# New issue orders for all five engines of a one-core ViT block

## The edit

Every list of calls is replaced by another of the same calls: the same instructions on the same engines with the same semaphores and buffers, in another order. The orders come from a plan made with the durations of the last trace. The cut below has the beginnings and ends of the lists.

```diff
         SyncE
-            load(4); load(5); load_w2(); load(6); spill1(0); load(7); spill1(1); load_lora(); load(8)
-            gather1(0); spill1(2); load_o1(); gather1(1); gather1(2); spill1(3); gather1(3); load(9); spill1(4)
-            spill1(5); gather1(4); load(10); gather1(5); load(11); load(12); spill1(6); spill1(7); gather1(6)
-            load_last(); gather1(7); gather1(8); spill2(0); gather2(0); spill2(1); spill2(2); gather2(1)
+            load(4); load(5); load(6); load(7); load_last(); load_w2(); spill1(0); spill1(1); load_lora()
+            load(8); load(9); gather1(0); gather1(1); load_o1(); spill1(2); gather1(2); spill1(3); spill1(4)
+            gather1(3); spill1(5); gather1(4); load(10); spill2(0); gather1(5); gather1(6); spill2(1)
+            gather2(0); spill1(6); gather1(7); load(11); spill1(7); gather1(8); gather2(1); spill2(2); load(12)
...
         TensorE
-            tokens(0); tokens(1); turn_xn(0); tokens(2); project_q1(0); project_k1(0); tokens(3); tokens(4)
-            turn_xn(1); tokens(5); project_q1(1); project_k1(1); turn_qk1(0); tokens(6); turn_xn(2); tokens(7)
+            tokens(0); tokens(1); turn_xn(0); tokens(2); project_q1(0); project_k1(0); tokens(3); turn_xn(1)
+            tokens(4); project_k1(1); project_q1(1); tokens(5); turn_qk1(0); turn_xn(2); tokens(6)
...
-            turn_qk2(15); output2(11); begin_qk2(16); output2(12); turn_prob(16); turn_cat(16); scores2a(17)
-            scores2b(17); turn_x2(17); end_k2(16); end_q2(16); values2(16); gate(17); turn_qk2(16)
-            begin_qk2(17); output2(13); turn_cat(17); scores2a(18); scores2b(18); turn_prob(17); end_k2(17)
-            end_q2(17); scores2b(19); turn_qk2(17); scores2a(19); values2(17); output2(14); scores2a(20)
-            turn_prob(18); scores2b(20); values2(18); scores2a(21); turn_prob(19); scores2b(21); values2(19)
+            begin_qk2(16); values2(15); output2(11); scores2a(17); turn_cat(16); turn_prob(16); output2(12)
+            end_k2(16); turn_x2(17); end_q2(16); scores2b(17); turn_qk2(16); gate(17); values2(16)
+            begin_qk2(17); output2(13); turn_cat(17); scores2a(18); scores2b(18); end_k2(17); turn_prob(17)
+            end_q2(17); scores2b(19); scores2a(19); turn_qk2(17); values2(17); output2(14); scores2a(20)
+            turn_prob(18); scores2b(20); values2(18); scores2b(21); turn_prob(19); scores2a(21); values2(19)
             turn_prob(20); output2(15); values2(20); turn_prob(21); output2(16); values2(21); output2(17)
         ScalarE
-            normalize0(0); cast_w1(0); copy_xnT(0); cast_w1(1); cast_w1(2); copy_v1(0); square_qk(0)
-            normalize0(1); copy_xnT(1); cast_w2(2); copy_v1(1); square_qk(1); cast_w2(1); normalize0(2)
+            cast_w1(1); normalize0(0); cast_w1(2); cast_w1(0); copy_xnT(0); square_qk(0); normalize0(1)
+            copy_v1(0); copy_xnT(1); copy_v1(1); square_qk(1); normalize0(2); normalize0(3); copy_q1(0)
...
         VectorE
-            embed(0); stats0(0); moments0(0); variance0(0); shift0(0); embed(1); low_x1(0); stats0(1); low_w1(0)
-            moments0(1); low_w1(2); embed(2); stats0(2); variance0(1); shift0(1); head_sums(0); embed(3)
+            embed(0); stats0(0); moments0(0); variance0(0); shift0(0); low_w1(2); low_x1(0); low_w1(0); embed(1)
+            stats0(1); embed(2); moments0(1); variance0(1); shift0(1); stats0(2); head_sums(0); rotate_own(0)
...
         GpSimd
-            power0(0); low_w1_first(); power0(1); rope_tables(); power_heads(0); power0(2); power0(3); power0(4)
-            power_heads(1); power0(5); power_heads(2); power0(6); power_heads(3); power_heads(4); power1(0)
+            power0(0); low_w1_first(); rope_tables(); power0(1); power_heads(0); power0(2); power0(3); power0(4)
+            power_heads(1); power0(5); power_heads(2); power_heads(3); power0(6); power_heads(4); power1(0)
...
```

More of the change, by code:

```diff
@@ L360, in _ @@
[L360 to L364, removed]
@@ L674, in _ @@
[L674 to L678, removed]
@@ L679, in _ @@
[L679 to L713, removed]
@@ L719, in _ @@
-            turn_prob(18); scores2b(20); values2(18); scores2a(21); turn_prob(19); scores2b(21); values2(19)
+            tokens(0); tokens(1); turn_xn(0); tokens(2); project_q1(0); project_k1(0); tokens(3); turn_xn(1)
+            tokens(4); project_k1(1); project_q1(1); tokens(5); turn_qk1(0); turn_xn(2); tokens(6)
+            project_k1(2); project_q1(2); turn_xn(3); scores1(0); turn_qk1(1); tokens(7); project_q1(3)
+            project_k1(3); tokens(8); turn_xn(4); scores1(1); turn_qk1(2); values1(0); project_q1(4)
@@ new lines, in _ @@
+            project_k1(4); turn_xn(5); values1(1); scores1(2); output1(0); project_k1(5); project_q1(5)
+            turn_qk1(3); values1(2); turn_xn(6); output1(1); turn_x2(0); scores1(3); turn_qk1(4); gate(0)
+            begin_qk2(0); values1(3); turn_qk1(5); scores1(4); output1(2); project_k1(6); turn_cat(0)
+            turn_x2(1); turn_xn(7); values1(4); end_q2(0); project_q1(6); end_k2(0); scores1(5); output1(3)
+            gate(1); tokens(9); project_k1(7); project_q1(7); begin_qk2(1); turn_xn(8); turn_x2(2); values1(5)
@@ new lines, in _ @@
+            scores1(6); turn_cat(1); turn_qk2(0); output1(4); project_k1(8); project_q1(8); end_q2(1); end_k2(1)
+            turn_qk1(6); scores2b(0); scores2a(0); gate(2); begin_qk2(2); turn_qk1(7); tokens(10); scores1(7)
+            turn_x2(3); turn_xn(9); turn_cat(2); values1(6); turn_qk2(1); scores1(8); project_k1(9); end_q2(2)
+            project_q1(9); scores2b(1); turn_x2(4); end_k2(2); values1(7); turn_qk1(8); scores2a(1); gate(3)
+            turn_prob(0); tokens(11); output1(5); turn_qk2(2); begin_qk2(3); turn_xn(10); values1(8); values2(0)
@@ new lines, in _ @@
+            turn_cat(3); output1(6); turn_prob(1); scores2a(2); scores2b(2); turn_qk1(9); values2(1); end_k2(3)
+            project_q1(10); end_q2(3); project_k1(10); output2(0); turn_x2(5); tokens(12); scores1(9)
+            turn_xn(11); gate(4); turn_qk2(3); begin_qk2(4); scores1(10); values1(9); turn_prob(2); scores2a(3)
+            scores2b(3); turn_x2(6); turn_cat(4); values2(2); output1(7); end_q2(4); end_k2(4); project_q1(11)
+            project_k1(11); gate(5); turn_qk2(4); output2(1); values1(10); tokens(13); scores2a(4); output1(8)
@@ new lines, in _ @@
+            scores2b(4); turn_prob(3); turn_cat(5); tokens(14); turn_xn(12); values2(3); turn_qk1(10)
+            begin_qk2(5); end_q2(5); end_k2(5); project_k1(12); project_q1(12); gate(6); turn_prob(4)
+            scores1(11); turn_x2(7); begin_qk2(6); turn_xn(13); output2(2); values1(11); turn_qk2(5); values2(4)
+            scores1(12); turn_cat(6); scores2a(5); turn_qk1(11); scores2b(5); end_q2(6); end_k2(6)
+            project_q1(13); project_k1(13); gate(7); turn_x2(8); tokens(15); scores1(13); turn_qk1(12)
@@ new lines, in _ @@
+            output1(9); scores2b(6); scores2a(6); turn_qk2(6); begin_qk2(7); values1(12); output2(3)
+            turn_prob(5); scores2a(7); turn_cat(7); values1(13); scores2b(7); values2(5); end_k2(7); end_q2(7)
+            output1(10); turn_xn(14); turn_prob(6); scores1(14); project_k1(14); project_q1(14); begin_qk2(8)
+            gate(8); turn_xn(15); turn_qk1(13); output2(4); values1(14); turn_qk2(7); values2(6); tokens(16)
+            turn_cat(8); turn_x2(9); scores2b(8); scores2a(8); end_q2(8); end_k2(8); project_k1(15)
@@ new lines, in _ @@
+            project_q1(15); turn_prob(7); gate(9); begin_qk2(9); turn_qk2(8); scores1(15); output1(11)
+            values2(7); turn_qk1(14); scores2a(9); scores2b(9); turn_cat(9); values1(15); turn_prob(8)
+            end_k2(9); end_q2(9); turn_xn(16); turn_x2(10); output2(5); values2(8); turn_qk2(9); gate(10)
+            tokens(17); turn_qk1(15); scores2b(10); scores2a(10); turn_cat(10); output1(12); project_k1(16)
+            begin_qk2(10); turn_x2(11); scores1(16); project_q1(16); end_k2(10); end_q2(10); scores1(17)
@@ new lines, in _ @@
+            turn_prob(9); turn_xn(17); values1(16); turn_prob(10); gate(11); output2(6); turn_qk2(10)
+            values2(9); output1(13); begin_qk2(11); scores2a(11); turn_cat(11); turn_qk1(16); output2(7)
+            values1(17); turn_x2(12); end_k2(11); end_q2(11); scores2b(11); values2(10); gate(12); turn_qk2(11)
+            scores1(18); output1(14); scores2a(12); scores2b(12); turn_cat(12); begin_qk2(12); project_k1(17)
+            end_q2(12); project_q1(17); end_k2(12); turn_prob(11); output2(8); values1(18); turn_x2(13)
@@ new lines, in _ @@
+            scores1(19); gate(13); turn_prob(12); scores2b(13); scores2a(13); turn_qk2(12); values2(11)
+            begin_qk2(13); output1(15); scores2a(14); turn_cat(13); scores2b(14); turn_x2(14); values2(12)
+            end_q2(13); end_k2(13); output2(9); turn_prob(13); gate(14); turn_qk1(17); values2(13)
+            begin_qk2(14); turn_qk2(13); output2(10); values1(19); scores1(20); turn_cat(14); scores2a(15)
```

(121 more changed lines are left out.)

213 lines of the change are left out of this document (90 added, 123 removed).

## The computation

```python
h = patches(img) @ W.T + b                                   # 2304 tokens x 192
h = h + attn(layernorm(h))     # rmsnorm of q and k per head, rope, (q.k/16)^2, causal, no softmax, Wo
h = h + ffn(layernorm(h))      # top-2 of 8 experts as a LoRA on q, k, v; softmax attention per image; Wproj
return h
```

## Baseline

| | before |
|---|---|
| median of 3 runs (lowest to highest) | 290.06 us (289.89 to 290.13) |
| the profiled execution: its own time, span | 291.11 us, 289.3 us |
| PE, PEld busy | 271.6 us (94%), 260.7 us (90%) |
| DVE, ACT, POOL busy | 223.2 us (77%), 202.0 us (70%), 131.9 us (46%) |
| mean granted TensorE clock | 0.988 |
| chain that ended last, by engine | PE 64%; DVE 16%; ACT 7%; issue 5%; POOL 4%; DMA 2% |
| HBM traffic | 13.63 MB read, 5.31 MB written, 65 GB/s |

### Profiler output for the unedited kernel

One profiled execution on the slowest core, in us unless ns is written; L12 is line 12 of the kernel. 1 busy time (PEld: TensorE's weight loads), 2 busy tenths in 40 slices (PEclk: granted clock), 3 DMA queues, 4 the chain that ended last, 5 costly groups with the idle time before them and its releaser, 6 DMA issues.

```text
span 289.3 us, 7497 instructions
## 1 busy us (share of the span) xinstructions
PE 271.6 (94%) x2250; PEld 260.7 (90%) x2250; DVE 223.2 (77%) x776; ACT 202.0 (70%) x585; POOL 131.9 (46%) x91
## 2 busy tenths in 40 slices
PE   4879999899999999999999999999999999998785
PEld 3769998799999899989999999999999999988674
DVE  2278999998977976798889688798787977776650
ACT  0435788686777868586767886877866897976741
POOL 6047999455558421565608452726205501221140
PEclk9999999999999999999999999999999999999995
DMA  6872423330211320021425001221120211012210
GB/s 169 315 244 72 128 54 79 91 126 21 50 43 30 86 56 14 8 77 35 100 50 162 2 14 38 67 65 32 41 46 28 55 35 35 15 30 39 74 36 27
DMA packets 43760, 19.43 MB, mean 67 GB/s; under 512 B 32590, under 2 KB 40847, under 8 KB 43722
## 3 DMA queue, kind: packets, MB, share of 16 engines
q1 hardware_dynamic: 42594, 18.22, 24.0%
q10 hardware_dynamic: 1128, 0.74, 1.0%
HBM read 13.63 MB, written 5.31 MB: 65 GB/s over the span
## 4 chain that ended last, share of the span: by engine, by line
PE 64%; DVE 16%; ACT 7%; issue 5%; POOL 4%; DMA 2%; SPq 1%; POOLq 0%; ACTq 0%; DVEq 0%
PE psum L376 9%; PE psum L603 7%; PE psum L401 6%; PE psum L649 6%; PE psum L470 6%; PE psum L487 5%; PE psum L665 4%; POOL rms L1363 3%; PE psum L501 3%; DMA x_sb<-in_x_tiles 2%; PE psum L572 2%; PE psum L574 1%; PE psum L576 1%; PE psum L575 1%; DVE den L1218 1%
## 5 line engine op out<-in xcount | busy, mean ns | idle before, releaser
L1363 POOL TENSOR_TENSOR rms<-ms,minus_half 128x24 f32<-128x24 f32 x18 | 76.4, 4246 | 22.7 <-DVE ms L1040 22.7
L1369 POOL TENSOR_TENSOR en<-en,rden 72x648 f32<-72x648 f32 (+1 forms) x22 | 29.1, 1322 | 61.4 <-DVE rden L1223 61.4
L401 PE MATMUL psum<-tok_w,x_sb 128*128 128x192 f32 x216 | 42.1, 349 | 5.2 <-DMA x_sb<-in_x_tiles 5.2
L401 PEld LDWEIGHTS psum<-tok_w,x_sb 128*128 128x128 f32 x216 | 37.8, 204 | 6.3 <-DMA x_sb<-in_x_tiles 6.0
L603 PE MATMUL psum<-k2T,q 96*72 96x108 f32 x256 | 29.2, 257 | 0.8 <-issue 0.5
L649 PE MATMUL psum<-prob,v2x 108*96 108x72 f32 x256 | 26.7, 255 | 1.1 <-ACT prob L893 1.1
L470 PE MATMUL psum<-q,k 96*108 96x72 f32 x256 | 27.6, 257 | 0.0
L649 PEld LDWEIGHTS psum<-prob,v2x 108*96 108x96 f32 x256 | 25.8, 171 | 1.7 <-issue 1.7
L603 PEld LDWEIGHTS psum<-k2T,q 96*72 96x72 f32 x256 | 25.0, 143 | 1.9 <-issue 1.0
L470 PEld LDWEIGHTS psum<-q,k 96*108 96x108 f32 x256 | 26.3, 175 | 0.3 <-issue 0.2
L487 PE MATMUL psum<-pat,v1x 108*96 108x72 f32 x256 | 26.1, 251 | 0.0
(11 more groups left out here) (140 smaller groups left out, 756.0 us busy)
## 6 DMA issues: line engine op xcount, KB each, us to landing
x_sb<-in_x_tiles SPq DMA_DIRECT2D x17, 384.0 KB, 3.6
v_rows<-v SPq DMA_DIRECT2D x36, 96.0 KB, 1.7
v1x<-v_rows SPq DMA_DIRECT2D x120, 13.5 KB
v2x<-v_rows SPq DMA_DIRECT2D x120, 13.5 KB
out_h<-out_all SPq DMA_DIRECT2D x18, 96.0 KB, 1.7
z2T<-in_w_qkv SPq DMA_DIRECT2D x2, 356.0 KB
tok_w<-in_w_tok SPq DMA_DIRECT2D x3, 192.0 KB, 3.6
w_in<-in_w_qkv SPq DMA_DIRECT2D x2, 288.0 KB, 8.2
```

Of the source, the lines that this page charges most:

```text
L401: mm = nc.tensor.matmul(ps_tok[t % 2], x_sb[t % NX][:, c, :], tok_w[:, c, :], start=(c == 0), stop=(c == CK - 1))
L1363: nc.gpsimd.tensor_tensor(rms[t % NB][:, :], ms[t % NB][:, :], minus_half[:, :], ALU.pow)\
L1369: nc.gpsimd.tensor_tensor(en[g % NB][:, :, 0:n, :], en[g % NB][:, :, 0:n, :], rden[g % NB][:, :, 0:n].unsqueeze(3).broadcast_to([2 * S, CH ...
```

## Forecast, written ahead of the run

The prediction took TensorE as the bound, busy 271.6 of 289.3 us, so only its idle time could be won. It summed 290.06 - 1.2 at the start + 0.5 for disorder = 289.4 us, range 287.2 to 291.3.

## Measured

New time over old: 0.992, so faster.

| | before | after |
|---|---|---|
| median (range) | 290.06 us (289.89 to 290.13) | 287.83 us (287.28 to 288.04) |
| ratio, 95% interval | | 0.992 (0.9904 to 0.9935) |
| the profiled execution: time, span | 291.11 us, 289.3 us | 287.28 us, 285.5 us |
| PE, DVE, ACT, POOL busy | 271.6, 223.2, 202.0, 131.9 us | 269.4, 223.3, 201.1, 132.3 us |
| mean granted TensorE clock | 0.988 | 0.999 |

A few executions of every kernel ran slow at a lower clock (one of the changed kernel's five, 292.46 us): the medians count them, the ranges and ratios do not.

The account below looks back on a forecast made before the run.

Parts of the forecast that it names:

- the first weights: Start: the first projection waits 2.08 us for their low part; VectorE's one-row subtraction would shrink from 1.98 to about 0.8.
- The sum at the start: First projection: the shorter subtraction brings it about 1.2 us earlier, near 16.6 us, counted as 1.2 us less time.
- The cast ahead of the first normalization: Start of ScalarE's list: `cast_w1(1)` may wait for its weights and hold the first transpose by up to 0.5 us.
- The earlier transpose of the second tile: TensorE's early list: `turn_xn(1)` ahead of `tokens(4)` starts the second tile earlier; no size of its own given.
- the full middle passes the lead on: From 30 to 50 us VectorE and TensorE are full: nothing is added, but work that began earlier ends earlier.
- The 0.5 us for disorder: Whole kernel: the new order's unforeseen waits on buffers and banks add 0.5 us.
- slower case: The 230 us of the middle: some ten new TensorE waits of 0.2 us, start's gain lost, 292.0 us; slower 0.28.
- The end: Tail: a fixed chain of the last softmax groups; swapping `scores2a(21)` and `scores2b(21)` barely moves it.

Follow-up runs that it names:

- rerun: The changed kernel measured once more, unedited, on the same chip as the kernel with cast_w1(1) moved back: 287.71 us, ratio 0.9899 to the kernel before.

## Looking back

### Why the forecast had the mechanism and too small a gain

**The main cause.** The forecast put the gain at the first weights, and the largest part that could be isolated is there. In the old order ScalarE cast the first part of the weights at 13.94 us, and GpSimd and VectorE then subtracted at the same time: VectorE's subtraction of one row took 1.98 us, and TensorE waited until 17.76 us. With the cast at the head of ScalarE's list GpSimd was done before VectorE began, the subtraction took 0.75 us, and the first projection started at 15.69. Moving this one call in the kernel before took it from 291.0 to 288.93 us (ratio 0.9929, 0.9895 to 0.9964), where the whole change had a ratio of 0.992 and, in a second measurement, 0.9899. Moving it back in the changed kernel cost 1.29 us (289.0 against 287.71). So one call of some 1,600 carries between 1.3 and 2.1 us of a gain of 2.2 to 2.8 us. The shares overlap: with the call moved back the rest still had a ratio of 0.9948 (0.9924 to 0.9973), about 1.5 us, and what carries that isn't shown. At the start it is not: in that kernel VectorE's subtraction kept its 0.75 us, but GpSimd's took 1.78 in place of 1.40 and began later, so the first projection came at 17.73 us. In its profile the lead at the last scores was 0.27 us, and the new ending adds 0.07.

**The sum at the start was too small.** The forecast took the shorter subtraction for the whole head start, 1.2 us, and had the projection near 16.6; the shortening was right (1.98 to 0.75 is 1.23), the head start was 2.07. It named VectorE's new order but gave it no price: before, `moments0(1)` and the subtraction of 64 rows (0.76 us) came behind the long one, from 16.70 to 17.71 us; after, the 64 rows were done at 13.47, in idle time, and the one-row subtraction was the last thing that the projection needed. That is 1.01 us, less 0.17 because the one-row subtraction itself began later (14.89 against 14.72): 1.23 + 1.01 - 0.17 = 2.07. With only the cast moved, the order stayed and the same head start (1.97) came in another way: the second tile's token matmuls took 2.22 us where the profile before has 3.71, and VectorE began its subtraction 0.73 us sooner. The profile of the kernel before was thus about half a microsecond unlucky: in the changed kernel with the old first calls put back, and quick token matmuls, the projection came at 17.24. Against that the head start is 1.55 us, and the forecast's term was 0.35 us too small; the other 0.5 us is by this estimate chance.

**The cast ahead of the first normalization** was to hold the first transpose by up to 0.5 us. It cost nothing: the weights had landed by 10.47 us, and the normalization began at 11.05 us, against 11.38 before.

**The earlier transpose of the second tile** (`turn_xn(1)` ahead of `tokens(4)`) happened: that tile's projection started at 21.11 us, before at 25.13. It isn't needed for the gain: with one call moved and TensorE's list untouched the lead was 1.97 us at the first projection and still 1.54 at the last scores.

**That the full middle passes the lead on** was right in the main: 2.07 us at the first projection and 2.11 at the last scores in the changed kernel, though VectorE was busy 19.54 of the 20 us from 30 to 50. With one call moved and the old middle, 1.54 of 1.97 us arrived.

**The 0.5 us for disorder had the wrong sign, and this is the step that failed beside the start.** The new middle met no net wait; against the kernel before with one call moved, the changed kernel was 0.57 us ahead at the last scores, 0.10 of it from the start (one profile of each). The waits that the forecast named for the slower side do exist, but only where lists of two plans are mixed: with SyncE's old list under the engines' new ones the kernel took 295.16 us, some 7 us more, with 5.5 us of TensorE waiting for gathered values in its profile. (The forecast's slower case, ten waits of 0.2 us, adds up to 292.06 us and not 292.0, and lay outside its own range, which ended at 291.3.)

**The end** was to stay as it was, and nearly did. The last reciprocal, moved ahead of an output addition of 0.36 us, brought the last transpose 0.29 us closer to the last scores (4.73 to 4.44 us), but TensorE then waited for the copied values that the next matmuls read, and the last output matmuls came only 0.07 us closer (7.50 to 7.43). Whether that 0.07 us is the swap of the last two score steps wasn't tested.

Together: 290.06 - 1.2 + 0.5 gave 289.4, against 287.83 measured. The forecast was 1.6 us too high: 0.5 for disorder that didn't come, 0.35 at the start, 0.07 at the end, and some 0.65 us that is not accounted for (0.47 of it may be the middle's lead named above). What stays open is how the 1.5 us of the rest divide between the middle and the other parts: no kernel with the new middle alone was run.

### What to carry to other kernels

Look in the trace for an operation that takes much longer than the same operation a few lines on (here 1.98 us for one row against 0.76 for 64 rows): what runs beside it is the suspect, and one moved call may be the cure. Where the bounding engine is nearly full to the end, most of what is won at its first real work is won for the kernel (1.54 of 1.97 us with one call moved); so cost the whole chain up to that work, not the longest link alone. Follow a shorter step to the end of the chain before counting it: 0.29 us at the last transpose was 0.07 us two steps later. And compare leads from more than one profile of a kernel, as one stretch alone moved them by 0.5 us. Orders from one plan belong together, the queue of transfers included: a mixed pair cost some 7 us.

### What the runs showed of the hardware

- GpSimd and VectorE subtracting two SBUF tensors at once nearly take turns, and the later one pays. With GpSimd 0.03 us ahead, VectorE took 1.98 us in place of 0.75 and ended 0.61 us after GpSimd; with VectorE 0.23 us ahead, GpSimd took 1.78 in place of 1.40. The Trainium skill (SBUF — State Buffer, section "SBUF: two separate sides") calls the port pair that the two share "an **exclusive lock**, not a bandwidth split", held by whichever starts first for its whole instruction. Both cases here agree to within 0.14 us: behind the other's end VectorE needed 0.61 us of its 0.75, and GpSimd 1.26 of its 1.40.
- The same clash recurs in the middle, and not with every GpSimd instruction. In the changed kernel VectorE's addition of two SBUF tensors took 1.37 us beside GpSimd's multiplication of 72x648. But it took 0.52 us inside GpSimd's power of 128x24, which lasts 4.17 us and reads SBUF as well; there the rule of the lock for the whole instruction doesn't show in the trace. VectorE's operations with one input in PSUM kept their length beside either (0.52 to 0.56 us for 128x384).

```profile
31.16 4.17 POOL L1362 TENSOR_TENSOR rms<-ms,minus_half 128x24 f32<-128x24 f32 x1 [1.27 <-DVE ms L1039]
34.65 0.52 DVE L1071 TENSOR_TENSOR own<-own,other 128x384 f32<-128x384 f32 x1
...
108.84 1.27 POOL L1368 TENSOR_TENSOR en<-en,rden 72x648 f32<-72x648 f32 x1 [2.58 <-DVE rden L1222]
109.16 1.37 DVE L1071 TENSOR_TENSOR own<-own,other 128x384 f32<-128x384 f32 x1
```

- The granted clock at the very end differs between executions of one kernel. From the last transpose to the end of the span the changed kernel took 6.42 us with the clock at 1.00 until 284 us, and 7.16 us in its rerun with the clock at 0.50 (1.2 GHz) from 282 us on; the kernel before took 7.82 us, and with one call moved and the clock at 1.00 until 284 us 6.16 us. TensorE works and pauses by turns there, with waits of 0.3 to 1 us.
- The second tile's 12 token matmuls took 3.71 us in the profile before and 2.22 in most others. In one execution that had 3.65 us the granted clock was 0.50 at that point; in the profile before it reads 1.00 there, and what slowed them is not shown.
